# A fused attention and expert kernel on eight cores: TensorE's waits merged, small TensorE jobs moved within a step, and the sums of expert rows moved to the last steps

### What does this kernel compute?

```python
xn = layernorm(x)                                   # x: (8, 1024, 256)
# attention, 16 heads of 16, with relative positions clipped to +-64
q, k, v = heads(xn @ Wq), heads(xn @ Wk), heads(xn @ Wv)
logits = (q k^T + q Ek[rel]^T + k Eq[rel]^T + Eq[rel].Ek[rel]) * 0.25
attn = softmax(logits)
att = attn @ v + sum_m attn[l, m] * Ev[rel[l, m]]
# experts: top 2 of 8, 128 slots each, for every 512 tokens' worth of a group (here 1024 tokens a core)
gate, idx = top_k(softmax(xn @ w_router), 2)
h = gelu(expert_in @ wi); out = h @ wo              # 256 -> 1024 -> 256
y = x + att + sum over the two picks of gate * out
```

### What was edited?

The waits of TensorE and SyncE are merged or dropped where another wait covers them (`far_probs`, `near_probs`, `values`, `rows`, `experts`, two semaphores for the near tiles in place of four). `ql_later` is moved from the end of the step to right behind the far scores in two of four steps (QL_EARLY). The near tiles leave `rows` and stand behind the far scores; ScalarE copies them at the end of its step. The sums of expert rows start at step 126 in place of 117, and the sum at FOLD moves from 125 to 134. At the start, a projection of q stands in front of the first scores, the others come a step earlier, the products with the picks' numbers move from step 2 to step 0, and the constant rows and pads of the odd groups' keys move from before the loop to steps 6 to 9 of GpSimd; those of `qa_odd` come by a DMA.

```diff
+QL_EARLY = (0, 3)
+PADS_AT = 6
-SUM = SPREAD + 4
+SUM = STEPS - 2
 FOLD = SUM + TOPK * NT // SUMS
...
@@ TensorE, ql_later
-                        pe.wait_ge(ql_ready, ql_reads(n - 1))
-                        ge(pe, rows_ready, quads_until(n, LROWS))
-                        ge(pe, near_read, quads_until(n, LNEAR))
+                        if quad_at(n, LROWS) is None and quad_at(n, LNEAR) is None:
+                            pe.wait_ge(ql_ready, ql_reads(n - 1))
+                        if quad_at(n, LROWS) is not None:
+                            pe.wait_ge(rows_ready, quad_at(n, LROWS) + 1)
+                        if quad_at(n, LNEAR) is not None:
+                            pe.wait_ge(near_read, quad_at(n, LNEAR) + 1)
...
@@ TensorE, far_probs, near_probs, values
-                    pe.wait_ge(rows_ready, k // QD + 1)
+                    if k % QD == 0:
+                        pe.wait_ge(rows_ready, k // QD + 1)
...
-                    pe.wait_ge(prob_ready, k + 1)
+                    if k + LT >= STEPS:
+                        pe.wait_ge(prob_ready, k + 1)
...
-                        pe.wait_ge(tpx_read, QD * (q + 1))
-                        pe.wait_ge(tpy_read, QD * (q + 1))
+                        if q == NQ - 1:
+                            pe.wait_ge(tpx_read, QD * (q + 1))
+                            pe.wait_ge(tpy_read, QD * (q + 1))
                     if "near" in BURSTS[at]:
-                        pe.wait_ge(near_read, q + 1)
                         pe.wait_ge(nearA_ready, q + 1)
...
@@ TensorE, rows
-                        ge(pe, near_read, quads_until(n - 1, LNEAR))
-                        pe.wait_ge(ql_ready, ql_reads(n - 1))
-                        pe.wait_ge(parts_ready, q + 1)
+                        if not ql_tile(n - 1):
+                            ge(pe, near_read, quads_until(n - 1, LNEAR))
+                        if ql_tile(n - 1):
+                            pe.wait_ge(ql_ready, ql_reads(n - 1))
+
+                        if n >= STEPS:
+                            pe.wait_ge(parts_ready, q + 1)
...
+                def near_tiles(n):
+
                     q = quad_at(n, LNEAR)
...
-                        for k in range(QD * q, QD * (q + 1), 2):
-                            pe.wait_ge(near_in[k // 2 % (NP // 2)], 16 * (k // NP + 1))
+                        pe.wait_ge(near_in[q % 2], 32 * (q // 2 + 1))
...
@@ TensorE, the step
                     if n + 1 < STEPS:
                         scores(n + 1, 1)
+
+                    near_tiles(n)
+                    if n % QD in QL_EARLY:
+                        ql_later(n)
                     if 0 <= n - LP < STEPS:
                         values(n - LP)
...
-                    if n < 2:
-                        project(q_banks[1][n], wq, 1, n).then_inc(q_done, 1)
-                    if n in (2, 4):
+                    if n == 0:
+                        project(q_banks[1][1], wq, 1, 1).then_inc(q_done, 1)
+                    if n in (1, 3):
...
-                    ql_later(n)
+                    if n % QD not in QL_EARLY:
+                        ql_later(n)
...
@@ GpSimd
                 pool.wait_ge(fold_done, NCH)
-                ones_and_pads(slice(GH, 2 * GH))
-                pool.drain()
-                p.memset(qa_odd[ROW_M:K_ALL].rearrange("k h n -> k (h n)").bitcast(F32), ONE_PAIR).then_inc(late_set, 1)
...
+                    if PADS_AT <= n < PADS_AT + 4:
+                        ins = ones_and_pads(slice(GH, 2 * GH), n - PADS_AT)
```

More of the change, by code:

```diff
@@ L98 @@
 WEIGHTS = (("wk", DH * D), ("wq", DH * D), ("wv", DH * D), ("wr", DH * E))
-IOTAS = P + 2 * TOPK * NT + 1
+IOTAS = P + 1
 def columns(packed, name):
@@ L264, in build @@
         prob, near = sb("prob", [P, NR, WIN]), sb("near", [P, NP, P])
-        slot_is, iotas = over(0, ("slot_is", [P, TOPK * NT, P], BF16), ("iotas", [P, IOTAS], F32))
+        slot_is, = over(0, ("slot_is", [P, TOPK * NT, P], BF16))
         nearT, nearA, out = (sb(n, s) for n, s in (("nearT", [P, QD, P]), ("nearA", [P, QD, P]), ("out", [P, 2, P])))
@@ L300, in build @@
         gate, chosen, where = (sb(n, [P, TOPK, NT]) for n in ("gate", "chosen", "where"))
+        iotas = sb("iotas", [P, IOTAS])
         slot_row, slot_none = sb("slot_row", [P, E]), sb("slot_none", [P, E])
@@ L368, in build @@
         kx_in, k_in, w_row_in, q_in = sem("kx_in"), sem("k_in"), sem("w_row_in"), sem("q_in")
-        late_set, x_rows_set = sem("late_set"), sem("x_rows_set")
+        late_set, x_rows_set, ones_in = sem("late_set"), sem("x_rows_set"), sem("ones_in")
         v_ones, v_done, v_read = (sem(n) for n in ("v_ones", "v_done", "v_read"))
@@ L382, in build @@
         tpx_done, tpx_read, tpy_done, tpy_read = (sem(n) for n in ("tpx_done", "tpx_read", "tpy_done", "tpy_read"))
-        win_out, near_in = [sem(f"win_out{n}") for n in range(NR // 2)], [sem(f"near_in{n}") for n in range(NP // 2)]
+        win_out, near_in = [sem(f"win_out{n}") for n in range(NR // 2)], [sem(f"near_in{n}") for n in range(NP // QD)]
         near_done, near_read, nearA_ready = sem("near_done"), sem("near_read"), sem("nearA_ready")
@@ L488, in group_loads @@
                                 if g == 1 and j == 0:
-                                    sp.wait_ge(late_set, 1)
+                                    sp.wait_ge(fold_done, NCH)
+                                    sp.dma_start(qa_odd[ROW_W:K_ALL].rearrange("k h n -> k (h n)").bitcast(U32), i["ones"]).then_inc(ones_in, 16)
                             if at < 3:
@@ L498, in group_loads @@
                             ge(sp, tpy_done, NT * GH * (g - 1))
+                        if at == 0 and g == 1:
+                            sp.wait_ge(late_set, 1)
                         if at == 0 and g == 2:
@@ L540, in step @@
                     if k % 2 == 0 and 0 <= k < STEPS:
-                        ge(sp, near_in[k // 2 % (NP // 2)], 16 * (k // NP))
+                        if k % QD == 0:
+                            ge(sp, near_in[k // QD % 2], 32 * (k // NP))
                         sp.wait_ge(prob_ready, k + 2)
@@ L553, in step @@
                         src = bass.AP(prow.tensor, (k % NP) * P * WIN, [[WIN + 1, P], [P * WIN, 2], [1, P]])
-                        sp.dma_start(near[:, k % NP:k % NP + 2, :], src).then_inc(near_in[k // 2 % (NP // 2)], 16)
+                        sp.dma_start(near[:, k % NP:k % NP + 2, :], src).then_inc(near_in[k // QD % 2], 16)
                     for hd in range(1, H):
@@ L565, in step @@
                             store_k(1, part)
-                    if n == FILL_AT[0]:
-                        sp.dma_start(iotas[:], i["iotas"]).then_inc(iotas_in, 16)
                     for k in range(TOPK):
@@ L581, in _ @@
                 sp.dma_start(consts[:, CONSTS_FIRST:], i["consts"][:, CONSTS_FIRST:]).then_inc(rest_in, 16)
+                sp.dma_start(iotas[:], i["iotas"]).then_inc(iotas_in, 16)
                 sp.dma_start(qa_even[ROW_W:K_ALL].rearrange("k h n -> k (h n)").bitcast(U32), i["ones"]).then_inc(q_in, 16)
@@ L664, in scores @@
                     hd, t = divmod(n, NT)
+                    if n == ST and half:
+                        pe.wait_ge(ones_in, 16)
                     if n % ST == 0 and half and hd >= GH:
@@ L738, in rows @@
                         last.then_inc(rows_done, 1)
+                def near_tiles(n):
                     q = quad_at(n, LNEAR)
                     if q is not None:
-                        ge(pe, rows_ready, quads_until(n - 1, LROWS))
-                        pe.wait_ge(ql_ready, ql_reads(n - 1))
-                        for k in range(QD * q, QD * (q + 1), 2):
-                            pe.wait_ge(near_in[k // 2 % (NP // 2)], 16 * (k // NP + 1))
+                        if not ql_tile(n - 1):
+                            ge(pe, rows_ready, quads_until(n - 1, LROWS))
+                        if ql_tile(n - 1):
+                            pe.wait_ge(ql_ready, ql_reads(n - 1))
+                        pe.wait_ge(near_in[q % 2], 32 * (q // 2 + 1))
                         for c in range(QD):
@@ L775, in experts @@
                             pe.wait_ge(wi_in[k % 2], 16 * (k // 2 + 1))
-                            pe.wait_ge(xinT_ready, e + 1)
+                            if j == 0 and before != "xin":
+                                pe.wait_ge(xinT_ready, e + 1)
                         mine = FT // UP // 2
@@ L787, in experts @@
                             pe.wait_ge(wo_in[k % 2], 16 * (k // 2 + 1))
-                            pe.wait_ge(hid_ready, UP * (e + 1))
+                            if j == 0:
+                                pe.wait_ge(hid_ready, UP * (e + 1))
                         for f in range(half * FT // 2, (half + 1) * FT // 2):
@@ L891, in _ @@
                     fold_chunk(k)
+                pe.wait_ge(fold_act, fold_reads(NCH - 4)[1])
+                project(q_banks[1][0], wq, 1, 0).then_inc(q_done, 1)
                 pe.wait_ge(k_in, 16 * SLOTS)
```

(67 more changed lines are left out.)

### Where does the old version spend its time?

The page is one execution under the profiler, slowest core; times in us unless marked ns, Lnnn a source line. Parts: engine busy times, 40 slices in busy tenths (PEclk is TensorE's granted clock), DMA queues, the critical chain, the costliest instruction groups (busy, mean ns, idle before and its releaser), DMA issues.

```text
span 494.7 us, 14944 instructions; the slowest of 8 cores (483.7 to 494.7 us)
## 1 busy us (share of the span) xinstructions
PE 426.5 (86%) x5470; PEld 337.1 (68%) x5470; DVE 377.5 (76%) x891; ACT 305.9 (62%) x740; POOL 229.6 (46%) x250
## 2 busy tenths in 40 slices
PE   0999998477999989999899999999899899857785
PEld 0548894134768768788788887878788678645573
DVE  7987286587878877878877888787878877859941
ACT  1453662255766667677677677767676767844572
POOL 6100006441644646666576666666566634523221
PEclk9986887655788879999999999999999989998799
DMA  8488891846676765778779887778884745671122
GB/s 202 173 241 249 237 237 44 270 121 206 169 200 208 248 204 167 197 247 214 222 211 269 234 225 241 196 232 256 262 221 135 208 126 139 200 253 60 54 64 87
DMA packets 103470, 95.59 MB, mean 193 GB/s; under 512 B 6837, under 2 KB 90038, under 8 KB 102621
## 3 DMA queue, kind: packets, MB, share of 16 engines
q1 hardware_dynamic: 101382, 90.22, 62.5%
q0 software_dynamic: 768, 2.10, 1.6%
q10 hardware_dynamic: 1248, 2.31, 1.3%
HBM read 51.28 MB, written 43.32 MB: 191 GB/s over the span
## 4 chain that ended last, share of the span: by engine, by line
PE 56%; DVE 20%; DMA 9%; issue 5%; SPq 4%; ACT 2%; DVEq 1%; POOLq 1%; POOL 0%; ACTq 0%
PE po L723 11%; PE lg L677 8%; PE pk L780 6%; PE pk L790 5%; DVE least L1560 4%; DVE lg L1567 4%; PE tpy L700 4%; PE tpx L687 4%; PE aux L746 3%; DVE xn L1611 2%; PE lg L808 2%; DVE fold L1282 2%; DMA prow<-prob 2%; PE tpy L687 2%; DMA spread<-out_d 2%
## 5 line engine op out<-in xcount | busy, mean ns | idle before, releaser
L1182 POOL TENSOR_TENSOR bandu<-fold,consts 128x256 f32<-128x256 f32 x128 | 105.8, 828 | 148.9 <-DVE nmax L1567 144.7
L1125 ACT ACTIVATE prob<-lg,nmax 128x256 f32<-128x256 f32 x128 | 62.0, 484 | 95.8 <-DVE nmax L1567 90.0
L1567 DVE CUSTOM_DVE_ANT_0 lg<-lg,bandu,least 128x512 f32<-128x512 f32 x128 | 97.1, 759 | 25.5 <-DVE least L1560 18.3
L1115 ACT ACTIVATE probT<-tpx 128x512 f32<-128x512 f32 x128 | 77.2, 603 | 25.3 <-PE tpx L687 24.8
L1560 DVE TENSOR_REDUCE least<-lg 128x1 f32<-128x512 f32 x128 | 87.4, 683 | 0.0
L723 PE MATMUL po<-probT,vals 128*18 128x128 f32 x2048 | 73.2, 287 | 0.7 <-DVE acc L1552 0.6
L677 PE MATMUL lg<-keys,qa_even 96*128 96x128 bf16 (+7 forms) x232 | 54.4, 317 | 13.8 <-DVE least L1560 10.2
L723 PEld LDWEIGHTS po<-probT,vals 128*18 128x18 f32 x2048 | 53.3, 102 | 17.4 <-issue 15.0
L1255 DVE SCALAR_TENSOR_TENSOR tlin<-consts,aux 128x128 f32<-128x128 f32 x113 | 39.0, 350 | 32.5 <-PE aux L644 31.6
L677 PE MATMUL lg<-keys,qa_odd 96*128 96x128 bf16 (+7 forms) x232 | 50.0, 293 | 14.2 <-DVE least L1560 11.7
L700 PE MATMUL tpy<-consts,prob 128*128 128x128 f32 x256 | 52.9, 291 | 1.6 <-ACT probT L1120 1.4
(11 more groups left out here) (228 smaller groups left out, 854.2 us busy)
## 6 DMA issues: line engine op xcount, KB each, us to landing
skew<-tlin SPq DMA_DIRECT2D x32, 512.0 KB, 5.4
prow<-prob SPq DMA_DIRECT2D x96, 128.0 KB, 3.4
fq<-skew SPq DMA_DIRECT2D x16, 512.0 KB, 5.7
near<-prow SPq DMA_DIRECT2D x64, 128.0 KB, 4.3
wi<-in_wi SPq DMA_DIRECT2D x16, 512.0 KB, 6.5
xn<-in_wo SPq DMA_DIRECT2D x16, 512.0 KB, 6.2
keys_x<-opnd_x SPq DMA_DIRECT2D x12, 288.0 KB, 6.1
keys<-opnd_k SPq DMA_DIRECT2D x24, 136.0 KB, 4.3
```

The lines of the kernel that those rows point to most:

```text
L1115: a.activation(places(NT // 2, NT), tpx[:], ACT.Exp, scale=-1.0).then_inc(tpx_read, 1)
L1125: a.activation(prob[:, n % NR], bank(near_bank(n))[:, 0:WIN], ACT.Exp, bias=nmax[:, n % NM:n % NM + 1], scale=-1.0).then_inc(prob_ready, 1)
L1182: p.tensor_tensor(bandu[:, n % NF, 0:WIN].rearrange("p (a c) -> p a c", a=2), fold[:, hd, t].rearrange("p (a c) -> p a c", a=1).to_broadca ...
L1567: v.tensor_tensor_reduce(yb, yb, bandu[:, n % NF], 1.0, found, ALU.add, ALU.min, accum_out=nmax[:, n % NM:n % NM + 1]).then_inc(max_ready, 1)
```

### How long did it take before?

| | |
|---|---|
| time, median of 3 runs | 498.19 us |
| the profiled execution's own time | 496.48 us |
| its span (slowest core, core 2) | 494.7 us |
| spans of the cores | 483.7 to 494.7 us |
| granted TensorE clock, cores 0 to 3 / 4 to 7 (median) | 0.893 / 0.936 |
| TensorE busy | 426.5 us (86%) |
| VectorE busy | 377.5 us (76%) |
| ScalarE busy | 305.9 us (62%) |
| GpSimd busy | 229.6 us (46%) |

### What was expected?

VectorE was taken to bound the steps from about 437.7 us, TensorE the middle (busy 96% from 240 to 320 us). 498.2 - 11.5 + 1 - 4 - 1 = 482.7 us, stated as 484, between 476 and 491.

### Did it help?

The edit saved 2.7% of the run time.

The changed kernel takes 484.99 us (median of 4 runs, 484.26 to 485.80) against 498.37 us for the kernel before in the same comparison: ratio 0.973, 95% interval 0.9708 to 0.9752. The profiled execution took 485.36 us, its span is 483.6 us on core 5 (the cores lie between 471.9 and 483.6 us), TensorE's mean granted clock 0.903 there, against 0.893 on the slowest core of before.

What follows compares the result with a forecast made beforehand.

Steps and rivals of the forecast that it cites:

- The main cause: Eleven steps from 117 to the last scores: without most sums of expert rows, 2.3 us a step, 11.5 us less.
- The drain, +1 us: After the last scores: the moved sums can hold up the norms of two late quads, charged at 1 us.
- The middle, -4 us: Some 300 us of TensorE-bound steps: more time for the shared bank's readers and fewer waits, up to 10 us, counted as 4.
- The half on the near tiles: Middle steps: moved near tiles give the shared bank's readers time; part of the 4 us gain, no size of its own.
- The half on the terms: Middle steps: moved position terms give the shared bank's readers time; part of the 4 us gain, no size of its own.
- The start, -1 us: The start of the kernel: the change there may give 1 us.

### Why the prediction held in its total, and which of its terms failed

The forecast was 484 us, from 476 to 491, and the time is 484.99 us, from 498.37 before. The total was good in part by luck: the main term was right in size, and two others were off by 7 us (the start) and by 13 us (the middle), in opposite directions. The sum itself gave 482.7 us; the 1.3 us up to 484 had no reason given.

- **The main cause, the sums of expert rows out of the steps that VectorE paces: right.** The prediction said that a wait of 4.4 us for the expert rows, 10.7 us of sums and 2.0 us for the last sum lie in the chain from step 117 on, that a step takes 2.3 us without them, and that this gives 11.5 us. Measured, step 116 to 127 takes 24.9 us on every core, where it took 36.9 to 40.0 us (by core): 2.26 us a step, and 12 to 15 us less. With this one line changed in the kernel before, the ratio is 0.9737 (0.9683 to 0.9791), 13 us: the whole net gain. With all of the change but this line it is 0.9966 (0.994 to 0.9992), 2 us. The wait for the rows is 1.7 to 4.7 us by core, 4.4 us on the slowest; what the stretch lost beside it is 10.3 to 10.4 us on all eight, so most of the gain is the work moved and not the wait. One reading failed: ScalarE was to set the 2.3 us of a step. The chain there is mostly VectorE's, whose pieces come to 1.8 us a step, as the prediction had it; the rest is two passages of 2.6 us through ScalarE and TensorE. That this adds up to nearly the 2.3 us is luck.

- **The drain, +1 us: near in size (+1.6 us), wrong in its way.** The norms were not held up: VectorE waits 1.1 and 2.0 us for TensorE ahead of two of them, with six sums ahead of the first and eight more ahead of the second. (From the last scores to the end of the span it is 19.9 us before, not 16.) What is on the path is GpSimd's mask of the last near tiles, `nearA`: 2.49 us in place of 1.28, beside the 2.02 us sum at FOLD and the one behind it, and TensorE waits 1.9 us for it. With the sums of expert rows put back into the steps the mask takes 1.27 us and TensorE waits 0.7 us. The one that starts later becomes longer: here the sum starts first, keeps its 2.02 us, and the mask takes 1.2 us more; in the kernel before with only the sums of expert rows moved, the mask starts 0.08 us ahead and keeps its 1.28 us, and the sum takes 3.08 us. The Trainium skill, "SBUF — State Buffer", "Who interferes with whom", says that a VectorE instruction with two SBUF inputs contends with a GpSimd instruction that reads SBUF; the rows agree, 1.28 against 2.49 us. The mask is not all of it: in that kernel, where it kept its 1.28 us, the drain grew as well, from 19.9 to 21.8 us, 1.5 us of it before the sum at FOLD began; why is open. The sums of expert rows have a mean of 748 ns in the loop, where GpSimd's bands run beside them, and 541 ns in the last steps and the drain, with medians of 485 and 478 ns. That fits the same cause, but no run isolates it.

- **The middle, -4 us: the step that failed.** The prediction put it that the moved position terms and near tiles give the readers of the shared bank time. Measured, steps 10 to 116 take 9.4 us more. The half on the near tiles is what failed. I looked at where TensorE makes them, and not at where ScalarE copies them: at the end of its step, behind an exponential that waits for VectorE. The bank stays taken until then, the step's position terms wait for it (19.4 us in all), and behind them in TensorE's queue stand the next scores, which VectorE needs. The third step of each quad became 3.33 us long in every quad, where before it took 2.1 to 2.7 us from step 32 to 104. With the copy alone moved ahead of the exponential it fell to 2.46 us, and the kernel took 473.5 us, 11.5 us less. Compared on cores at a like granted clock (0.89 to 0.91), steps 10 to 116 take 309.6 to 311.6 us before, 319.0 to 320.9 us in the changed kernel, 309.6 to 309.7 us with the copy ahead, and 306.0 to 308.2 us with the near tiles at their old place on both engines. So without this wait the middle gains some 1 to 4 us, and the forecast 4 were near; the wait turned them into a loss. The half on the terms is borne out in its sign: with them late in all steps (and the copy ahead of the exponential) the kernel took 480.6 us, with them early 473.5 us. It is not shown to come from the readers' time: TensorE's wait for VectorE's read ahead of the rows of minima differs by only 1.4 us in all.

- **The start, -1 us: mis-sized.** Step 0 to 10 became 8.0 us shorter. VectorE had stood 3.9 us in step 2 for the load of a small table, issued only at 88.34 us because SyncE's queue first waited 12.0 us for GpSimd's constant rows, ready at 85.8 us. I had seen the load's new place in the diff and not this wait in the trace. With the load alone put back into the loop, step 0 to 10 still took 35.8 us, against 35.1, and the kernel 484.0 us: with the wait ahead of it gone, its own place brings nothing. How the rest of the 8 us divides among the earlier projections and the shorter memsets was not tried alone.

Of the middle's loss, 5.9 us fall between step 10 and 32, the two slowest cores compared. The copy and the clock both have a part in it, and the cores of one execution tell them apart. At a granted clock of 0.89 to 0.91 over the span these 22 steps take 64.9 to 66.2 us before and 69.0 to 71.8 us after; on the cores with the higher clock they take 61.3 to 63.4 us before (0.93 to 0.94) and 66.1 and 66.8 us after (0.96). So the change costs some 4 us here at either clock, and within one kernel the lower clock costs some 2 to 5 us. With the near tiles back at their old place the cores at the lower clock take 64.2 to 65.9 us, as before; with the copy alone ahead of the exponential they take 68.2 us, so some of the loss here stays with the late near tiles or with that execution.

The waits that other waits cover, dropped or merged, were never tried alone; the idle time ahead of the near tiles and the rows of minima did go from 2.6 to 0.4 us in 80 us, but with the moves.

### What carries over to other kernels?

Move work that is only due at the end out of the steps in which its engine sets the pace and into the drain, where that engine idles; here one constant gave 13 us. When a shared buffer's producer is moved later, look at the reader's own order: its copy must not land behind an operation that waits for a third engine, as the buffer's next user then waits for all three. And in a queue that is served in order, look at what stands in front of a late load before moving the load.

### What did the runs show that I had not expected?

A copy of 0.6 us, moved by one operation on an engine that is busy 63% of the span, changed the time by 11.5 us of 485 (2.4%), since it stood between two other engines. The third step of a quad, 2.1 to 2.7 us before, then took 3.33 to 3.39 us in all 18 quads between step 32 and 104: a step of the same length each time was the sign of the late copy. And of a GpSimd operation of 1.28 us and a VectorE sum of 2.02 us that overlap, the one that started later took 1.1 to 1.2 us more (2.49 us for the first, or 3.08 us for the second), in two kernels with opposite orders of the two.
